# Ten of sixteen sequences sorted by expert in the first feed-forward in place of nine

## The edit

Ten sequences are sorted in the first feed-forward and six are whole. The number of tiles of the first stream follows (2 * 10 + 7 = 27). Four routes stay between the whole sequences. Six go into the attention's first three sequences, two in each; the fourth has the last sends, and the first stream begins a sequence earlier. The stream has three routes of the second feed-forward in place of four, and the attention after it has nine in place of eight. `side(n) = (n + WHOLE) % 2` changes with WHOLE, and so the first sequence's gates go to the tile in which W1s and W2 are staged; they wait for the splits of these.

```diff
-NJOBS = 9, 12
-EXTRA = 4
+NJOBS = 10, 12
+EXTRA = 3
...
-EARLY = 5
-LAST = NJOBS[0] - EARLY - 1, 12
-RUSH = LAST[0] + 1, LAST[1] + 1
+EARLY = WHOLE - 2
+RUSH = WHOLE - 3, 13
...
 def job_at(s):
-    return s + EARLY if 0 <= s < RUSH[0] else s - TILED + GROUP[1] + EXTRA if TILED <= s < RUSH[1] else None
+    return s - TILED + GROUP[1] + EXTRA if TILED <= s < RUSH[1] else None
+def two_at(s):
+    return (EARLY + 2 * s, EARLY + 2 * s + 1) if 0 <= s < RUSH[0] else None
... SyncE
             for e in range(0, E, AHEAD):
-                sp.wait_ge(sm["w1_shifted"], CHUNKS if e else CHUNKS // 2)
+                if e < E // 2:
+                    sp.wait_ge(sm["w1_low"], (e + AHEAD) * T // (PAIR * F))
+                else:
+                    sp.wait_ge(sm["w2_low"], (e + AHEAD - E // 2) * T // (PAIR * F))
                 spread_part(0, e)
...
-                    load(*((8, 4), (4, 3), (12, 4))[n - 1])
+                    load(*((7, 4), (4, 2), (11, 5))[n - 1])
... TensorE, attention
+                        if hg == 0 and two_earlier is not None:
+                            pe.wait_ge(sm["r_pos"], two_earlier[1] + 1)
+                        if hg == 1 and two is not None:
+                            pe.wait_ge(sm["r_xnT"], two[0] + 1)
+                        if hg == 2 and two is not None:
+                            pe.wait_ge(sm["r_xnT"], two[1] + 1)
+                    if k == 2 and hg == 1 and two is not None:
+                        route_logits(pe, two[0])
+                    if k == 2 and hg == 2 and (two is not None or job is not None):
+                        route_logits(pe, job if two is None else two[1])
+                    if k == 2 and hg == 3 and two is not None:
+                        route_counts(pe, two[0])
+                        if s == RUSH[0] - 1:
+                            group_base(pe, 0)
+                    if k == 6 and hg == 0 and two is not None:
+                        route_turn(pe, two[0])
+                    if k == 6 and hg == 1 and (two is not None or job is not None):
+                        route_turn(pe, job if two is None else two[1])
+                    if k == 6 and hg == 3 and two is not None:
+                        pe.wait_ge(sm["r_pos"], two[0] + 1)
+                        route_counts(pe, two[1])
... VectorE, attention
+                if hg == 0 and two_earlier is not None:
+                    route_slots(dve, two_earlier[1])
+                if hg == 1 and two is not None:
+                    route_copy_rows(dve, two[0])
+                if hg == 1 and two is not None:
+                    route_copy_logits(dve, two[0])
+                if hg == 2 and two is not None:
+                    route_copy_logits(dve, two[1])
+                if hg == 0 and two is not None:
+                    route_rows(dve, two[0])
+                    route_rows(dve, two[1])
+                if hg == 1 and two_earlier is not None:
+                    route_gates(dve, two_earlier[1])
+                if hg == 1 and two is not None:
+                    route_rank(dve, two[0], (0, 1))
+                    route_copy_rows(dve, two[1])
+                if hg == 2 and two is not None:
+                    route_rank(dve, two[0], (2,))
+                if hg == 3 and two is not None:
+                    route_gates(dve, two[0])
+                    if s == RUSH[0] - 1:
+                        group_tails(dve, 0)
+                    route_slots(dve, two[0])
+                    route_rank(dve, two[1])
+                    if s + 1 < RUSH[0]:
+                        route_stats(dve, two_at(s + 1)[0])
+                        route_stats(dve, two_at(s + 1)[1])
+                if s == TILED - 1 and 0 < hg <= EXTRA:
+                    route_stats(dve, GROUP[1] + hg - 1)
... GpSimd, attention
-                pool.wait_ge(sm["a_probs"], first + (LAST_PACE if s == RUSH[1] else PACE)[i])
+                pool.wait_ge(sm["a_probs"], first + (LAST_PACE if s in RUSH else PACE)[i])
...
-                if s == TILED - 1 and i in (9, 10, 12, 15):
-                    extra = GROUP[1] + (9, 10, 12, 15).index(i)
+                if s == TILED - 1 and i in (9, 12, 15):
+                    extra = GROUP[1] + (9, 12, 15).index(i)
                     norm_pool(pool, "r_", extra, route_place(extra))
-                if s == RUSH[0]:
-                    if half == 0:
-                        pool.wait_ge(sm["a_probs"], first + LAST_SENDS[i])
-                        send(pool, earlier, i)
+                if two_earlier is not None:
+                    paced(i)
+                    send(pool, two_earlier[i // (TOPK * J)], i % (TOPK * J))
```

More of the change, by code:

```diff
@@ L62 @@
 LAST_PACE = 2, 3, 5, 6, 8, 9, 11, 12, 14, 15, 17, 18, 20, 21, 23, 24
-LAST_SENDS = 2, 4, 6, 8, 10, 12, 14, 16
 COLLECTED = {14: (1, 1, 1, 1, 1, 1, 1, 2) * 2, 15: (1, 1, 1, 1, 1, 1, 1, 2) * 2}
@@ L168, in job_at @@
 def job_at(s):
-    return s + EARLY if 0 <= s < RUSH[0] else s - TILED + GROUP[1] + EXTRA if TILED <= s < RUSH[1] else None
-def late(s):
-    return s >= TILED
+    return s - TILED + GROUP[1] + EXTRA if TILED <= s < RUSH[1] else None
+def two_at(s):
+    return (EARLY + 2 * s, EARLY + 2 * s + 1) if 0 <= s < RUSH[0] else None
 def extra_at(i, step):
@@ L307, in build @@
         found = sb("found", [P, 2, TOPK, J, D])
-        scratch = found[:, 1, :, :, :].rearrange("p k j d -> p (k j d)")
+        scratch = found[:, 0, :, :, :].rearrange("p k j d -> p (k j d)")
         past = scratch[:, 0:TILES * E].rearrange("p (t e) -> p t e", e=E)
@@ L431, in x_loaded @@
         def x_loaded(s):
-            return x_in_sems[{0: 0, 1: 1, 2: 2, 3: 2, 4: 3, 5: 3, 6: 3, 7: 4}.get(s, 3 + s // 4)]
+            return x_in_sems[{0: 0, 1: 1, 2: 2, 3: 2, 4: 3, 5: 3, 6: 4}.get(s, 5 + s // 11)]
         def stream(a, b):
@@ L547, in _ @@
             for e in range(0, E, AHEAD):
-                sp.wait_ge(sm["w1_shifted"], CHUNKS if e else CHUNKS // 2)
+                if e < E // 2:
+                    sp.wait_ge(sm["w1_low"], (e + AHEAD) * T // (PAIR * F))
+                else:
+                    sp.wait_ge(sm["w2_low"], (e + AHEAD - E // 2) * T // (PAIR * F))
                 spread_part(0, e)
             for n in range(1, WHOLE):
-                if n == 1:
-                    sp.wait_ge(sm["w1_low"], CHUNKS)
-                    sp.wait_ge(sm["w2_low"], CHUNKS)
                 reached(sp, sm["f_scaled"], (n - 1) * E)
@@ L1102, in ffn_vector @@
                             route_stats(dve, EARLY)
+                            route_stats(dve, EARLY + 1)
                     if n < WHOLE:
@@ L1530, in group_homes @@
             slots = slotf[:, 0:NJOBS[y], :, :].rearrange("p n k j -> p (n k j)")
-            room = probs[:, 0, :, :].rearrange("p o t -> p (o t)") if y else pairs[0]
+            room = probs[:, 0, :, :].rearrange("p o t -> p (o t)")
             beyond = room[:, 0:n * (E - 1)].rearrange("p (n e) -> p n e", e=E - 1)
@@ L1763, in attn_tensor @@
                 s, hg = g // G, g % G
-                job, earlier = job_at(s), job_at(s - 1)
+                job, earlier, two, two_earlier = job_at(s), job_at(s - 1), two_at(s), two_at(s - 1)
                 for k in range(UNITS):
@@ L1785, in attn_tensor @@
                             pe.wait_ge(sm["f_xl"], WHOLE + 1)
-                        if hg == 1 + int(late(s)) and job is not None:
+                        if hg == 1 and two is not None:
+                            pe.wait_ge(sm["r_xnT"], two[0] + 1)
+                        if hg == 2 and two is not None:
+                            pe.wait_ge(sm["r_xnT"], two[1] + 1)
+                        elif hg == 2 and job is not None:
                             pe.wait_ge(sm["r_xnT"], job + 1)
-                        if hg == 2 and job is not None and not late(s):
-                            pe.wait_ge(sm["r_lg"], job + 1)
                         elif hg == 2 and s + 1 < S:
@@ L1792, in attn_tensor @@
                         attn_turn(pe, g + 1)
-                    if k == 2 and hg == 0 and s in LAST:
+                    if k == 2 and hg == 0 and s == RUSH[1] - 1:
                         pe.wait_ge(sm["a_operands"], g + 2)
-                        group_base(pe, LAST.index(s))
+                        group_base(pe, 1)
                     if k == 2 and hg == 0 and s in RUSH:
@@ L1798, in attn_tensor @@
                         group_total(pe, RUSH.index(s))
-                    if k == 2 and hg == 2 and job is not None and late(s):
+                    if k == 2 and hg == 1 and two is not None:
                         pe.wait_ge(sm["a_operands"], g + 2)
-                        route_logits(pe, job)
+                        route_logits(pe, two[0])
+                    if k == 2 and hg == 2 and (two is not None or job is not None):
+                        pe.wait_ge(sm["a_operands"], g + 2)
+                        route_logits(pe, job if two is None else two[1])
```

(68 more changed lines are left out.)

## The computation

```python
def ffn(x):                                   # Wg 128x8, W1 8x128x256, W2 8x256x128
    probs = softmax(x @ Wg + bg)
    w, idx = top_k(probs, 2);  w = w / sum(w)
    comb = sum(one_hot(idx, 8) * w[..., None], axis=1)
    h = relu(einsum('nd,edh->enh', x, W1) + b1[:, None, :])
    y = einsum('enh,ehd->end', h, W2) + b2[:, None, :]
    return einsum('end,ne->nd', y, comb)
def attn(x):                                  # 16 heads of 8
    c = xh - mean(xh, axis=1)
    p = softmax(einsum('bthd,bThd->bhtT', c, c))
    return einsum('bhtT,bThd->bthd', p, xh)
x = x + 0.5 * ffn(layernorm(x))
x = x + attn(layernorm(x))
x = x + 0.5 * ffn(layernorm(x))
```

## Where the time went without the edit

| | before |
|---|---|
| median of 3 runs | 1036.1 us (1033.15 to 1039.47) |
| profiled execution: time, span | 1031.16 us, 1029.3 us |
| PE busy | 973.8 us, 95% |
| ACT busy | 833.7 us, 81% |
| DVE busy | 791.9 us, 77% |
| POOL busy | 528.7 us, 51% |
| DMA moved | 96.15 MB |

### One profiled run, no edit

One profiled execution on the slowest core, in us unless ns is written; L12 is line 12 of the kernel. 1 busy time (PEld: TensorE's weight loads), 2 busy tenths in 40 slices (PEclk: granted clock), 3 DMA queues, 4 the chain that ended last, 5 costly groups with the idle time before them and its releaser, 6 DMA issues.

```text
span 1029.3 us, 20328 instructions
## 1 busy us (share of the span) xinstructions
PE 973.8 (95%) x6512; PEld 545.9 (53%) x6512; DVE 791.9 (77%) x2255; ACT 833.7 (81%) x1194; POOL 528.7 (51%) x623
## 2 busy tenths in 40 slices
PE   7999999999999999999999999998999998989995
PEld 5787777533332488843333323332688872246774
DVE  6999999867767789857777777776788764368997
ACT  4655553699999988889999999998899888966653
POOL 5546777744344314354677766676100006555775
PEclk8999999999999999999999999999999999999998
DMA  6533333000051234420111111161344421233443
GB/s 193 183 128 135 103 101 106 14 18 20 19 152 57 75 127 165 151 92 22 37 37 35 37 34 37 39 197 39 113 134 146 144 96 42 62 126 109 134 154 123
DMA packets 59821, 96.15 MB, mean 93 GB/s; under 512 B 9179, under 2 KB 30403, under 8 KB 59715
## 3 DMA queue, kind: packets, MB, share of 16 engines
q1 hardware_dynamic: 47568, 71.50, 21.5%
q0 software_dynamic: 10752, 22.04, 7.2%
q10 hardware_dynamic: 1396, 1.31, 0.4%
HBM read 56.36 MB, written 38.45 MB: 92 GB/s over the span
## 4 chain that ended last, share of the span: by engine, by line
PE 54%; ACT 21%; issue 12%; DVE 6%; POOL 4%; DMA 2%; another core or an unknown queue 1%; SPq 0%; ACTq 0%; POOLq 0%; DVEq 0%
ACT probs L2006 13%; PE ps L1746 9%; ACT sums L2006 6%; PE ps L1731 5%; POOL found L1686 3%; PE ps L720 3%; PE ps L1363 3%; PE ps L736 3%; PE ps L1364 3%; PE ps L1365 2%; PE ps L1349 2%; PE ps L741 2%; PE ps L722 2%; PE ps L721 2%; PE ps L737 2%
## 5 line engine op out<-in xcount | busy, mean ns | idle before, releaser
L2006 ACT ACTIVATE probs<-ps 128x1024 f32<-128x1024 f32 x344 | 336.3, 1126 | 14.3 <-PE ps L1731 14.0
L1686 POOL DMA_INDIRECT found<-tiles,home x168 | 167.8, 999 | 190.1 <-ACT sums L2006 123.0
L1674 POOL DMA_INDIRECT sorted<-xn,slot x168 | 168.3, 1002 | 180.6 <-ACT probs L2006 63.5
L1746 PE MATMUL ps<-probs,value 128*32 128x512 f32 x1376 | 185.5, 611 | 2.8 <-ACT probs L2006 1.4
L2006 ACT ACTIVATE sums<-ps 128x1024 f32<-128x1024 f32 x168 | 174.1, 1127 | 5.6 <-PE ps L1731 4.7
L1176 ACT ACTIVATE high<-ps 128x512 fp32r<-128x512 f32 x176 | 101.3, 593 | 75.4 <-PE ps L722 56.5
L1731 PE MATMUL ps<-shared 32*128 32x512 f16 x1024 | 145.7, 385 | 14.8 <-ACT probs L2006 6.0
L1731 PEld LDWEIGHTS ps<-shared 32*128 32x128 f16 x1024 | 38.7, 91 | 151.4 <-ACT probs L2006 69.5
L995 DVE SCALAR_TENSOR_TENSOR low<-ps,high 128x512 fp32r<-128x512 f32 x176 | 112.8, 680 | 8.0 <-ACT high L1176 7.2
L1252 POOL TENSOR_TENSOR sums<-sums 128x512 f32<-128x512 f32 x59 | 76.3, 1293 | 63.8 <-DVE sums L1027 46.3
L1746 PE MATMUL ps<-sums,value 128*32 128x512 f32 x672 | 89.5, 604 | 0.1
(11 more groups left out here) (202 smaller groups left out, 1870.1 us busy)
## 6 DMA issues: line engine op xcount, KB each, us to landing
found<-sorted SPq DMA_DIRECT2D x56, 256.0 KB
tiles<-sums SPq DMA_DIRECT2D x56, 256.0 KB
probs<-gates SPq DMA_DIRECT2D x24, 512.0 KB
wide<-gates SPq DMA_DIRECT2D x20, 512.0 KB
sorted<-zeros SPq DMA_DIRECT2D x16, 512.0 KB
out<-X SPq DMA_DIRECT2D x15, 256.0 KB
sorted<-xn,slot POOLq DMA_INDIRECT x168
found<-tiles,home POOLq DMA_INDIRECT x168
```

What stands on the lines that cost most here:

```text
L1674: nc.gpsimd.indirect_dma_start(sorted_rows[group_of(q)], bass.IndirectOffsetOnAxis(ap=slot[:, q % XNS, k, j:j + 1], axis=0), xn[:, rows_sl ...
L1686: nc.gpsimd.indirect_dma_start(found[:, q % 2, k, j, :], None, tile_rows[group_of(q)], bass.IndirectOffsetOnAxis(ap=home[:, q, k, j:j + 1] ...
L1746: ins = nc.tensor.matmul(ps[q * W:(q + 1) * W, MIX, :], value[:, s % 2, sd, j, m, q, :], ring[ring_at(g * UNITS + 2 * j + q // 2)][:, q % ...
L2006: nc.scalar.activation(ring[ring_at(n)], ps[:, score_banks(n), :], ACT.Exp, scale=SCORE).then_inc(sm["a_probs"], 1)
```

## Forecast, written ahead of the run

TensorE was taken as full in the whole-sequence feed-forward and tile stream, TensorE and ScalarE together in the attention. Sum: 1036.1 - 17 + 4.5 + 2 + 1.5 - 0.5 = 1026.6 us; predicted 1027 us, range 1019 to 1037.

## On the chip

The edit cost 1.5% of the run time.

| | before | after |
|---|---|---|
| median | 1034.84 us (10 runs, 1030.14 to 1039.47) | 1049.79 us (10 runs, 1046.17 to 1055.41) |
| ratio, with its 95% interval | | 1.0149 [1.0122, 1.0176] |
| profiled execution: time, span | 1031.16 us, 1029.3 us | 1041.55 us, 1039.8 us |

The kernel became 1.5% slower, where 0.9% faster had been forecast. The profiled execution was the fastest of the changed kernel, so the two traces account for 10.5 us of the 15. The other runs of the changed kernel had a mean granted clock of 0.969 to 0.982, this one 0.983. The kernel before had 0.985 to 0.991 in seven runs on the chip of the first four experiments, and 0.976 to 0.991 in 22 runs on the two other chips.

The account below looks back on a forecast made before the run.

Parts of the forecast that it names:

- The gain: First feed-forward and tile stream: one whole sequence fewer and two tiles more, -25 + 8 = -17 us.
- One whole sequence fewer: Whole-sequence feed-forward, first Relu to first Exp: one sequence takes near 25 us, so -25 us.
- later gates at the start: Kernel start: six of eight experts' gates wait for the last splits of the weights, estimated +1.5 us.
- Two tiles more: Tile stream: 25 tiles take 3.9 us each, so two more cost +8 us.
- less a route: Stream: one route fewer there is worth -0.5 us.
- the 36 us of a stretch of the trace: Attention: 36 us a sequence, with PE busy 35.5, ACT 35.9 and DVE 25.5 us of it.
- I put 1.5 us on each of three sequences, +4.5 us: Attention's three two-route sequences: a second route's added work on PE and DVE costs 1.5 us each, +4.5 us.
- the second route's work on TensorE: Attention: a second route adds transposes (0.59 us), logits (0.54 us) and counts to PE.
- That VectorE's order holds the copies that TensorE waits for: Attention: a second route adds some twenty small operations to DVE, whose order also holds copies PE waits for.
- +2 us on the start of the stream: Stream start: sixteen last sends run up to score 24 of 32; first tile loads only after they land, +2 us.
- The side that was called the strongest way to a loss: Attention: DVE's order falls behind, three sequences lose 5 us each, stream 5 us late, about 1038 us; slower by over 0.5%: 0.10.

Follow-up runs that it names:

- the first four experiments: Changed kernel with last sends early, 1.0108, logits' copy later, 1.0125, or short ranks, 1.0097; kernel before with its four attention routes two a sequence, 1.0177 of before.

## Review

### Why the prediction was wrong

The time was put at 1027 us and is 1.0149 times that of before. The main cause is that an attention sequence that holds two routes takes 35.4 us (the mean of three, from one sequence's centring to the next) in place of 29.7. Its TensorE work fits; what doesn't fit is GpSimd's sixteen sends, which come in runs without a pause, and the chain of VectorE's small operations for two ranks that TensorE's order waits for. With no sends for these routes, with ranks of 4 operations in place of 14 and the first route's logits copied later, and with TensorE's work left in, a sequence took 30.4 us and the kernel 0.9942 [0.9904, 0.998] of before.

- **The gain was nearly right.** One whole sequence fewer was put at 25 us, less 1.5 us for later gates at the start; the first Exp came 24.5 us earlier. Two tiles more, less a route, were put at +7.5 us; the stretch that holds the stream grew by 5.0 us. Together that is 3.5 us more gain than was put down.
- **A sequence's length was misread.** The prediction took the 36 us of a stretch of the trace for a sequence. It is 29.7 us (32 Exp over 128x1024, one every 0.93 us). A stretch of round length shows how full the engines are and not how long a stage is. The first thing that this hid is GpSimd's room: 16 sends at 1.27 us are 20 us, and with 6.6 us for normalising, squares and values they take 27 of the 29.7 us, so that whatever makes GpSimd late turns the sends into a run without pauses.
- **"I put 1.5 us on each of three sequences, +4.5 us" is the step that failed.** Those three sequences grew by 17.0 us. The prediction had added up the second route's work on TensorE; just that was cheap, 0.7 us a sequence. That VectorE's order holds the copies that TensorE waits for was named, but not followed through: behind the counts of the first route it has slots, a rank of fourteen operations and the statistics of two sequences before the slots of the second, 6 us in a row (204.8 to 211.0 us), and TensorE's next transposes wait 0.9 us for them; the copy of the second route's rows costs it 1.1 us more at 193.8 us, and the sums for the next sequence's means come late too. In the kernel without these routes' sends, shortening the ranks and copying the first route's logits later took the three sequences from 101.3 to 91.2 us, 3.4 us each.
- **The sends had no term in these sequences.** They were counted as data and not as a disturbance. Bunching the eight sends of each of four sequences in the kernel before, with the same instructions on TensorE and VectorE, cost 2.8% [2.55%, 3.07%]: in each run TensorE's results are seen 1.5 to 3 us late, TensorE runs dry, and its granted clock is 0.50, 1.2 GHz, for 10.2 us. The changed kernel has such runs without having been told to: VectorE's statistics of the next two routes come at the end of a sequence, GpSimd then normalises both (209.9 to 213.3 us) before the first of sixteen sends, and catches up with sends every 1.27 us. One gap of 2.8 us from 223.0 us has both causes at once: the copy of the logits sees them late, and the sums that TensorE waits for stand behind it. Replacing all sends of these routes by direct DMAs of one row took the changed kernel from 1.0149 to 1.0033 [1.001, 1.0056] of before; it also halves GpSimd's time for each, from 1.0 to 0.5 us.
- **"+2 us on the start of the stream" was 9.6 us.** The mechanism was right: the last send leaves GpSimd at 315.5 us, behind three normalisings of extra sequences, the last Exp is over at 313.6 us, and the first tile is transposed at 321.5 us. What was missed is that all the sixteen sends run late and not the last one alone. Giving the last sends out early did not win it back (1.0108 of before, [1.0075, 1.0141], which the changed kernel's interval overlaps), since it made longer runs of sends in the same sequence, with gaps of TensorE of 3.83 and 2.79 us.
- **The side that was called the strongest way to a loss** (VectorE's order no longer keeps up, 5 us on each of three sequences, and the stream late by 5 us) was the case that came, with 5.7 us on each sequence and 9.6 us on the stream. Its sum was wrong too: with the prediction's other terms it makes 1040 us and not 1038, outside the stated range of 1019 to 1037 either way.

The Trainium skill, in "Perfetto Trace Analysis", section "Summary: the profiler window per engine type", says that the end shown for a TensorE instruction is an estimate and that the time in which its semaphore spreads isn't shown. This agrees with the trace of the kernel before with bunched sends: scores issued at 269.14 us with 0.55 us of duration, their reader at 272.55 us with 3.86 us put down to no engine. So it stays open whether the matmul itself or its signal was late.

How the effect splits between the two causes in the changed kernel isn't exact, because they meet in the same gaps. Of the 17.0 us in the three sequences, leaving out the sends alone took 4.8 us, and short ranks and the later copy as well 10.1 us more; 2.1 us are left. Short ranks alone, with the sends in, took 3.1 us. A kernel with sixteen sends a sequence and pauses between them wasn't run. The 5 us by which the unprofiled runs lose more than the profiled one go with the lower granted clock of these runs, which was seen but not tested.

### What to carry to other kernels

When work is moved into a stage that is full, sum up each engine's room in one period of the stage, the one that seems idle too: GpSimd was 43% busy there, and with its sends doubled its work is 27 of the 29.7 us. Take the length of the period from two starts of an operation that runs once in it. Give out indirect DMAs with pauses where there is room, and look for late readers of TensorE's results behind each run of them: four runs of eight in a full attention cost 30 us.

### What the runs showed of the hardware

- With eight indirect DMAs of GpSimd (128 rows of 512 bytes) given out every 1.27 us in each of four attention sequences, what follows TensorE's instructions started 1.5 to 3 us late, from about the fourth or fifth of a run until it was over, with the DMA engines 10 to 17% busy around three of the four runs. Given out every 1.8 to 4.9 us (two intervals were 1.3 and 1.7 us), in the attention of the kernel before, they left no gap of TensorE over 1.0 us between 200 and 336 us. With one-row direct DMAs of GpSimd in place of the changed kernel's, every gap of TensorE over 0.7 us in its three sequences with two routes ended with a result of VectorE. Not every run holds something up: in the kernel before, five collects every 1.27 us from 855.0 us on were followed by a gap of 2.2 us, and five sends every 1.30 us from 699.6 us on by none over 0.8 us. What is held, and where, the traces don't show.
- In the first attention and at the stream's start, TensorE's granted clock fell to 0.50, the 1.2 GHz level, in or behind every gap of 1.9 us and more but one (2.0 us from 292.9 us in the changed kernel), and behind four of the many gaps of 1.2 us. It stayed there for 3.4 to 10.2 us. Where TensorE worked at this level for 3.0 to 6.8 us behind a gap, that is an estimated 1.5 to 3.4 us more than the gap itself lasts; the same four transposes took 1.11 us there and 0.63 us at full clock. The Trainium skill, in "TensorE: Matmul & The Clock Gate", section "What's actually happening", has two rates, 1.2 and 2.4 GHz; the trace agrees: in the changed kernel's attention, stretches of 1 us read 0.50 or 1.00 but where the clock changes.
